# Graph network kernel: turns in one pass over the array, a turned score row, and a new written-out order of work

## The chip, the cores and the metric

The kernel runs on one core of one Trainium2 chip. The metric is the device time of one execution in microseconds (us), from the device's own clock; three runs of the kernel before are shown and their median counts. TensorE (PE) multiplies, VectorE (DVE), ScalarE (ACT) and GpSimd (POOL) work on vectors, SyncE (SP) issues transfers.

## The reference

Eight graphs of 1024 nodes with 128 features each (`x`: 8 x 1024 x 128, f32) and an adjacency matrix each (`adj`: 8 x 1024 x 1024, int32). Four layers follow one another, each on the layer-normed input, and each adds to `x`:

```python
h = relu(layernorm(x)); x = x + att0(h, adj)   # logits h W a12 (h W)^T + s1_i + s2_j, leaky relu, masked softmax, elu
h = relu(layernorm(x)); x = x + gru(h, adj)    # 3 steps: A^T (h weight[i]), then a GRU cell with h as its state
h = relu(layernorm(x)); x = x + att2(h, adj)   # logits s1_i + s2_j, masked softmax, elu
h = relu(layernorm(x)); x = x + att3(h, adj)   # the same with a leaky relu and biases
```

In att2 and att3 a logit is a sum of one number of the row's node (`s1`) and one of the column's node (`s2`), each a product of the node's features with a vector. The graphs don't depend on one another.

## The kernel before, in words

**Tiling.** Nodes lie on the 128 partitions, so a graph has T = 8 tiles of 128 nodes and H = 2 halves of four tiles. All graphs share two slots of buffers: graph k uses slot k mod 2, so graph k + 2 starts when graph k has left its buffers, and two graphs are under way at a time.

**An attention layer** of one graph: statistics (`stats`, `mean_var`, `rstd`, `shift`), normed rows (`h_nat`), their transposition on TensorE (`turn`, line 535), relu on the way out of PSUM (`hT`); values and `s1` by one product (`vals`, line 552, 129 columns per tile, `vals_out` copies them out); the row `s2` for all partitions by a product with a matrix whose 128 columns are one vector (`s2`, line 569, from `hT`). Then per tile of nodes `t`: `best` (DVE, line 879: logits plus mask, and the row's maximum), `less` (DVE), `leaky` (ACT, line 695; not in att2), `probs` (ACT exponential, line 702), `pturn` (line 590: eight transpositions of 128 x 128), `keep` (line 708 on ACT or 897 on DVE: out of PSUM into `turned`), `weigh` (line 601: eight f32 products of 129 columns, each recorded as two MATMULs), `mixed`, `elu`, `x`. att0 has `q` and `logits` instead of `s2`.

**The GRU layer**: three rounds of `gather` (line 618), `gate` (lines 525 to 527) and cell arithmetic; `back` (line 651) transposes the new state. All its products split a number into two F32R parts and have 512 columns.

**Transpositions** are `pe.transpose(out, tile, ident[:])` with f32 operands: the tile is the loaded weight, the identity moves. There are 1536 of `pturn`, 256 of `turn`, 192 of `back`.

**Order of work.** `order_of_work` writes out every engine's order while the program is built. It keeps a list of ready steps; a step's start is the latest of its engine's free time, its space in PSUM or SBUF, and its inputs' ends; the step with the earliest start goes next, and among equals the one with the higher rank. Where a step may run on ACT or on DVE, the one that ends it first by `COST` gets it. The rank is the longest path that lies ahead plus a lead for the graphs of slot 0:

```python
rank = {name: ahead[name] + (HEAD_START if name[1] % 2 == 0 else 0.0) for name in needs}   # HEAD_START = 130.0
```

**Setup** stands ahead of that order: all weights are awaited, PE and DVE make the derived weights one after the other (lines 478 to 509 and 741 to 789, 15 to 27 us), and then graph 0 starts. Raw weights lie in the adjacency buffer of slot 1, so the load of graph 1's adjacency waits for the setup's end (line 1036).

Of the kernel before, what the change touches and what calls it, by code (L numbers as in the profile page):

```python
# [14 lines left out]
P = 128  # L15
# [25 lines left out]
def build(nc, counts, x, adj, p0, p1, p2, p3, out):  # L41
# [7 lines left out]
    VW = D + 1  # L49
    CHUNK = 2  # L50
# [4 lines left out]
    with ExitStack() as ctx:  # L55
# [16 lines left out]
        scores = sb("scores", [P, SCORES, N])  # L72
        gru_hn = [sb(f"gru_hn{k}", [P, N]) for k in SLOTS] * PAIRS
# [6 lines left out]
        extra = [sb(f"extra{k}", [P, N]) for k in SLOTS] * PAIRS  # L80
# [4 lines left out]
        for k in SLOTS:  # L85
            at = (nc.sbuf_base + 31) // 32 * 32
            sb(f"part_place{k}", [P, 2 * N + 8])
            part_hi.append(nc.alloc_sbuf_tensor_at(f"part_hi{k}", [P, N], F32R, offset=at))
# [5 lines left out]
        sum_hi, vals, sum_lo, h_nat = [], [], [], []  # L94
        for k in SLOTS:
            at = (nc.sbuf_base + 31) // 32 * 32
            sb(f"vals_place{k}", [P, T * VW + 8])
            sum_hi.append(nc.alloc_sbuf_tensor_at(f"sum_hi{k}", [P, N], F32R, offset=at))
            vals.append(nc.alloc_sbuf_tensor_at(f"vals{k}", [P, T, VW], F32, offset=at))
# [4 lines left out]
        sum_hi, vals, sum_lo, h_nat = sum_hi * PAIRS, vals * PAIRS, sum_lo * PAIRS, h_nat * PAIRS  # L104
# [12 lines left out]
        ident = sb("ident", [P, P])  # L117

# [4 lines left out]
        w_vals = sb("w_vals", [P, 3, VW])  # L123
        bias3 = sb("bias3", [P, VW])
# [3 lines left out]
        v_s2 = sb("v_s2", [P, 2, P])  # L128
# [9 lines left out]
        weights = steps("weights_ready")  # L138
        setup_pe = steps("setup_products")
        loaded_w = sem("loaded_w")  # L140
# [9 lines left out]
        setup_at = [base + edge_bytes]  # L150

        def raw_tile(name, shape):
            tile = nc.alloc_sbuf_tensor_at(name, shape, F32, offset=setup_at[0])
            setup_at[0] += (4 * int(np.prod(shape[1:])) + 31) // 32 * 32
            return tile

        raw = {n: raw_tile(f"raw_{n}", s) for n, s in {
            "W0": [P, D], "W0T": [P, D], "a_12": [P, D], "a12WT": [P, D], "W2": [P, D], "W2T": [P, D], "W3": [P, D],
            "w_ih": [P, 3, D], "w_ihT": [P, 3 * D], "w_hh": [P, 3, D], "weight": [P, GRU_LAYERS, D], "weightT": [P, GRU_LAYERS, D],
            "a_1": [P, 1], "a_2": [P, 1], "a2": [P, 2], "ai_w": [P, 1], "aj_w": [P, 1], "aij": [P, 1],  # L160
            "W_b": [P, 1], "b_rep": [P, D], "aib": [P, 1], "ajb": [P, 1]}.items()}
# [5 lines left out]
        def everywhere(ap, n):  # L167
# [3 lines left out]
        loads = [  # L171
            (raw["W0"][:], p0["W"]), (raw["W2"][:], p2["W"]), (raw["W3"][:], p3["W_w"]), (raw["a_12"][:], p0["a_12"]),
            (raw["w_hh"][:], p1["w_hh"].rearrange("(g p) d -> p g d", p=P)), (raw["w_ih"][:], p1["w_ih"].rearrange("(g p) d -> p g d", p=P)),
            (raw["weight"][:], p1["weight"].rearrange("l d e -> d l e")),
            (w0_1[:], p0["W_1"]), (w_vals[:, 0, 0:D], p0["W_2"]), (w_vals[:, 1, 0:D], p2["W"]),
            (raw["a_1"][:], p0["a_1"]), (raw["a_2"][:], p0["a_2"]),
            (raw["ai_w"][:], p3["ai_w"].rearrange("o p -> p o")), (raw["aj_w"][:], p3["aj_w"].rearrange("o p -> p o")),
            (raw["W_b"][:], column(p3["W_b"])), (bias3[:, 0:D], everywhere(p3["W_b"], D)),
            (raw["aib"][:], everywhere(p3["ai_b"], 1)), (raw["ajb"][:], everywhere(p3["aj_b"], 1)),
        ]  # L180
        loads += [(raw["a2"][:, c:c + 1], p2["a"][c * P:(c + 1) * P, :]) for c in range(2)]
        for g in range(3):
            loads += [(b_ih[:, g:g + 1], column(p1["b_ih"][g * D:(g + 1) * D])), (b_hh[:, g:g + 1], column(p1["b_hh"][g * D:(g + 1) * D]))]
        N_LOADS = len(loads)
# [10 lines left out]
            "stats": {"DVE": 0.8}, "mean_var": {"DVE": 0.33}, "rstd": {"POOL": 2.0}, "shift": {"DVE": 0.2},  # L195
            "h_nat": {"ACT": 0.8, "DVE": 0.55}, "turn": {"PE": 0.44}, "hT": {"ACT": 0.5, "DVE": 0.6},
            "hT_split": {"DVE": 1.06}, "nat_split": {"DVE": 1.06}, "q": {"PE": 0.7}, "q_hi": {"ACT": 0.59}, "q_lo": {"DVE": 0.67},
            "vals": {"PE": 0.45}, "vals_out": {"ACT": 0.36, "DVE": 0.34}, "s1": {"DVE": 0.42}, "own": {"PE": 0.9}, "own_out": {"ACT": 0.52, "DVE": 0.6},
            "s2": {"PE": 1.75}, "logits": {"PE": 1.4}, "best": {"DVE": 1.26}, "less": {"DVE": 0.33}, "leaky": {"ACT": 1.06}, "probs": {"ACT": 1.05},
            "pturn": {"PE": 0.44}, "keep": {"ACT": 0.5, "DVE": 0.61}, "weigh": {"PE": 0.9}, "mixed": {"DVE": 0.6},  # L200
            "elu": {"ACT": 0.54}, "x": {"DVE": 1.33},
            "gather": {"PE": 0.93}, "sum_hi": {"ACT": 0.5, "DVE": 0.6}, "sum_lo": {"DVE": 0.61},
            "gate": {"PE": 1.4}, "gate_out": {"ACT": 0.64}, "r_n": {"DVE": 0.65}, "n_sum": {"DVE": 0.61}, "n": {"ACT": 0.68},
            "h_less_n": {"DVE": 0.61}, "z_part": {"DVE": 0.7}, "state": {"DVE": 0.66}, "state_hi": {"ACT": 0.65, "DVE": 0.45},
            "state_lo": {"DVE": 0.61, "POOL": 1.6}, "back": {"PE": 0.44}, "nat_hi": {"ACT": 0.5, "DVE": 0.6}, "nat_lo": {"DVE": 0.6},
# [3 lines left out]
        HEAD_START = 130.0  # L209
# [41 lines left out]
        def list_attention_steps(k, L):  # L251
            for g, r in enumerate(GROUPS):
                step("vals", k, L, g, after=[("hT", k, L, h) for h in sorted({t // TH for t in r})], takes=("bank", (k, L, "vals", g), 1), until=[("vals_out", k, L, g)])
                step("vals_out", k, L, g, after=[("vals", k, L, g)])
            step("s1", k, L, after=[("vals_out", k, L, g) for g in range(len(GROUPS))])
            if L == "att0":
                for h in range(H):
                    step("q", k, h, after=[("hT_split", k, L, h)], takes=("bank", (k, "q", h), 1), until=[("q_lo", k, h)])
                    step("q_hi", k, h, after=[("q", k, h)])
# [3 lines left out]
            else:  # L263
                step("s2", k, L, after=[("hT", k, L, h) for h in range(H)], takes=("bank", (k, L, "s2"), 2), until=[("best", k, L, t) for t in range(T)])
            for t in range(T):
                if L == "att0":
                    step("logits", k, t, after=[(s, k, h) for s in ("q_hi", "q_lo") for h in range(H)], takes=("bank", (k, "logits", t), 2), until=[("best", k, L, t)])
                step("best", k, L, t, after=[("logits", k, t) if L == "att0" else ("s2", k, L), ("mask", k, t)],
# [5 lines left out]
                for h in range(H):  # L274
                    step("pturn", k, L, t, h, after=[("probs", k, L, t)], takes=("bank", (k, L, "pturn", t, h), 1), until=[("keep", k, L, t, h)])
                    step("keep", k, L, t, h, after=[("pturn", k, L, t, h)], takes=("turned", (k, L, t), 1), until=[("weigh", k, L, t, i) for i in range(H)])
                    last = ("weigh", k, L, t, h - 1) if h else ("weigh", k, L, t - 1, H - 1) if t else None
                    step("weigh", k, L, t, h, after=[("keep", k, L, t, h), ("s1", k, L), last], takes=("bank", (k, L, "acc", t // 2), 1), until=[("mixed", k, L, t // 2)])
# [8 lines left out]
        def list_gru_steps(k):  # L287
            for h in range(H):
                step("nat_split", k, h, after=[("h_nat", k, "gru", t) for t in range(h * TH, (h + 1) * TH, 2)])
            for l in range(GRU_LAYERS):  # L290
# [10 lines left out]
                for h in range(H):  # L301
                    hidden = [("hT_split", k, "gru", h)] if l == 0 else [("state_lo", k, l - 1, h)]
                    for g in (2, 0, 1, 3):
                        after = hidden + ([("sum_lo", k, l, h)] if g != 2 else []) + ([("gate", k, l, h, 0), ("gate", k, l, h, 2)] if g == 3 else [])
                        step("gate", k, l, h, g, after=after, takes=("bank", (k, "gate", l, h, g), 1),
                             until=[("gate_out", k, l, h, g) if g < 3 else ("n_sum", k, l, h)])
                        if g < 3:
                            step("gate_out", k, l, h, g, after=[("gate", k, l, h, g)] + [("gather", k, l, i, PARTS - 1) for i in range(H)])
# [15 lines left out]

        for k in range(GRAPHS):
            list_steps(k)

        def order_of_work():
            def cost(name):
                if name[0] in ("mask", "edges") and name[1] >= 2:  # L330
# [52 lines left out]
            while ready:  # L383
                best = None
                for name in ready:
# [4 lines left out]
                    for e, c in cost(name).items():  # L390
                        at = max([space, free[e]] + [end[n] + (LATENCY[engine_of[n]] if engine_of[n] != e else 0.04) for n in needs[name]])
                        options.append((at + c, at, e, c))
                    fin, at, e, c = min(options)
# [82 lines left out]
        def _(pe):  # L476

            pe.wait_ge(*ident_ready.at("ident"))
            pe.wait_ge(loaded_w, 16 * N_LOADS)

            def tr(b, src):
                return pe.transpose(bank(b)[:, 0:P], src, ident[:])

            tr(0, raw["W0"][:]).then_inc(*setup_pe.done("W0T"))
            tr(1, raw["W3"][:]).then_inc(*setup_pe.done("W3"))
            tr(2, raw["W2"][:]).then_inc(*setup_pe.done("W2T"))
            for g in range(3):
                tr(3 + g, raw["w_hh"][:, g, :]).then_inc(*setup_pe.done("w_hh", g))
            pe.wait_ge(*weights.at("copies1"))
            for g in range(3):  # L490
                tr(3 + g, raw["w_ih"][:, g, :]).then_inc(*setup_pe.done("w_ih", g))
            for l in range(GRU_LAYERS):
                tr(l, raw["weight"][:, l, :]).then_inc(*setup_pe.done("weight", l))
            pe.wait_ge(*weights.at("copies2"))
            for l in range(GRU_LAYERS):
                pe.matmul(bank(l)[:, 0:3 * D], raw["weightT"][:, l, :], raw["w_ihT"][:], start=True, stop=True).then_inc(*setup_pe.done("wg_in", l))
            pe.matmul(bank(3)[:, 0:P], raw["a_12"][:], raw["W0T"][:], start=True, stop=True).then_inc(*setup_pe.done("a12W"))

# [593 lines left out]
```

## Time and profile before

| | us |
|---|---|
| median of 3 runs (1310.21 to 1313.65) | 1311.03 |
| the profiled execution's own time | 1313.26 |
| its span, first to last instruction | 1311.4 |
| granted TensorE clock, mean | 0.968 |
| PE busy, 7732 instructions | 1188.7 (91%) |
| PE weight load busy | 1040.7 (79%) |
| DVE busy | 989.5 (75%) |
| ACT busy | 794.3 (61%) |
| POOL busy | 490.7 (37%) |

An f32 product is two MATMUL records, a transposition or an F32R product one. A MATMUL's recorded duration contains its way through the array, of which the next one's covers a part: what one costs in a stream is the distance between starts, or the time of a merged piece in the chain of waits divided by its count.

### The profile page before, as it was taken

What the parts mean: (1) busy time and instruction counts of PE and PEld (TensorE: products, weight loads), DVE (VectorE), ACT (ScalarE), POOL (GpSimd) and SP (SyncE); (2) the same over time, 40 slices, a digit from 0 to 9 for tenths busy, and PEclk for the clock granted to TensorE, in tenths of its full rate; (3) what the DMA queues carried; (4) which work ended last, traced back from release to release, by engine and by line L of the source; (5) the groups of instructions that cost most, each with busy time, mean ns of one, the idle gap of its engine ahead of it and who ended that gap; (6) DMA issues with size and microseconds to landing.
All of it is one profiled execution on the core that took longest, in us unless ns stands there. A gap on an engine that the chain in (4) does not pass through costs nothing. (4 is left out here: it accounts for less than half of the span.)

```text
span 1311.4 us, 22710 instructions
## 1 busy us (share of the span) xinstructions
PE 1188.7 (91%) x7732; PEld 1040.7 (79%) x7732; DVE 989.5 (75%) x2600; ACT 794.3 (61%) x1141; POOL 490.7 (37%) x254
## 2 busy tenths in 40 slices
PE   2899989999989999999989998999989999978677
PEld 1688878878878988988768988888768888866567
DVE  4986587986678998867668998977667899654665
ACT  0666565766456887763447787774446788733347
POOL 5810012970011599951100299881100099000000
PEclk9899989999999999999989999999999999989788
DMA  7100300100330011000123001000030000000000
GB/s 252 71 1 1 127 3 1 31 3 3 126 127 3 2 33 33 1 1 1 45 85 129 1 17 49 2 1 1 1 128 1 2 17 25 9 1 0 1 0 17
DMA packets 30224, 44.53 MB, mean 34 GB/s; under 512 B 3360, under 2 KB 21920, under 8 KB 30112
## 3 DMA queue, kind: packets, MB, share of 16 engines
q1 hardware_dynamic: 27984, 42.54, 9.0%
q8 instruction: 66, 1.08, 0.3%
q10 hardware_dynamic: 2128, 0.53, 0.2%
q14 instruction: 46, 0.38, 0.1%
HBM read 38.87 MB, written 4.19 MB: 33 GB/s over the span
## 5 line engine op out<-in xcount | busy, mean ns | idle before, releaser
L601 PE MATMUL psum<-vals,turned 128*128 128x129 f32 x3072 | 402.8, 276 | 7.6 <-ACT turned L708 4.0
L601 PEld LDWEIGHTS psum<-vals,turned 128*128 128x128 f32 x3072 | 373.8, 192 | 17.3 <-issue 4.5
L879 DVE CUSTOM_DVE_ANT_0 scores<-psum,mask 128x1024 f32<-128x1024 f32 x192 | 232.5, 1217 | 38.4 <-PE psum L590 13.7
L590 PE MATMUL psum<-ident,scores 128*128 128x128 f32 x1536 | 223.4, 278 | 26.2 <-ACT scores L702 21.6
L1000 POOL TENSOR_SCALAR rstd<-mean_var 128x4 f32<-128x4 f32 x64 | 13.2, 207 | 591.1 <-DVE mean_var L812 568.3
L1008 POOL TENSOR_SCALAR mask<-adj_in 128x1024 bf16<-128x1024 int32 x56 | 205.4, 3669 | 61.2 <-DVE top L879 42.1
L702 ACT ACTIVATE scores<-scores,shift_by 128x1024 f32<-128x1024 f32 x192 | 217.1, 1145 | 15.7 <-DVE shift_by L889 10.2
L708 ACT ACTIVATE turned<-psum 128x512 f32<-128x512 f32 x275 | 159.2, 592 | 99.2 <-PE psum L590 96.0
L590 PEld LDWEIGHTS psum<-ident,scores 128*128 128x128 f32 x1536 | 182.1, 143 | 39.7 <-ACT scores L702 12.9
L1013 POOL TENSOR_SCALAR edges<-adj_in 128x1024 fp32r<-128x1024 int32 x51 | 187.1, 3690 | 0.6
L695 ACT ACTIVATE scores<-scores,s_col 128x1024 f32<-128x1024 f32 x128 | 146.3, 1148 | 36.2 <-DVE top L879 22.1
L618 PE MATMUL psum<-edges,part_hi 128*128 128x512 f32 x384 | 157.6, 410 | 2.7 <-issue 1.6
L618 PE MATMUL psum<-edges,part_lo 128*128 128x512 f32 x384 | 154.8, 403 | 0.0
L932 DVE TENSOR_TENSOR sum_lo<-psum,sum_hi 128x512 fp32r<-128x512 f32 x48 | 33.1, 689 | 110.7 <-ACT sum_hi L717 110.6
L717 ACT ACTIVATE sum_hi<-psum 128x512 fp32r<-128x512 f32 x46 | 27.4, 596 | 111.6 <-PE psum L618 111.6
L897 DVE COPY turned<-psum 128x512 f32<-128x512 f32 x109 | 74.4, 686 | 27.1 <-PE psum L590 25.9
L618 PEld LDWEIGHTS psum<-edges,part_hi 128*128 128x128 f32 x384 | 74.7, 194 | 21.8 <-issue 2.4
L618 PEld LDWEIGHTS psum<-edges,part_lo 128*128 128x128 f32 x384 | 74.5, 194 | 17.0
L669 ACT ACTIVATE h_nat<-xs,shift,rstd 128x128 f32<-128x128 f32 x110 | 47.8, 486 | 58.3 <-DVE shift L817 58.3
L1002 POOL TENSOR_TENSOR rstd<-rstd,minus_half 128x4 f32<-128x4 f32 x64 | 67.5, 1054 | 5.3
L535 PE MATMUL psum<-ident,h_nat 128*128 128x128 f32 x256 | 42.2, 292 | 28.2 <-DVE h_nat L825 15.7
L525 PE MATMUL psum<-hT_hi,wg_h_hi 128*128 128x512 f32 x144 | 61.6, 428 | 6.5 <-DVE hT_lo L836 2.2
(140 smaller groups left out, 1999.4 us busy)
## 6 DMA issues: line engine op xcount, KB each, us to landing
adj_in<-in_adj SPq DMA_DIRECT2D x32, 1024.0 KB, 9.1
xs<-in_x SPq DMA_DIRECT2D x16, 256.0 KB, 2.9
out_x<-h_nat SPq DMA_DIRECT2D x16, 256.0 KB, 2.6
raw_w_ih<-in_L_gnn_w_ih ACTq DMA_DIRECT2D x1, 192.0 KB, 4.3
raw_w_hh<-in_L_gnn_w_hh SPq DMA_DIRECT2D x1, 192.0 KB, 4.6
raw_weight<-in_L_gnn_weight SPq DMA_DIRECT2D x1, 192.0 KB, 4.9
raw_W<-in_L_gnn_W ACTq DMA_DIRECT2D x1, 64.0 KB, 2.8
raw_a<-in_L_gnn_a ACTq DMA_DIRECT2D x1, 64.0 KB, 3.4
```

The costliest lines, as they stand in the source:

```text
L525: pe.matmul(to, a_hi, b_hi, start=start, stop=False, skip_group_check=not group)
L590: m = pe.transpose(tile_of(to, i), tile_of(scores_of(k, L, t), h * TH + i), ident[:])
L601: m = pe.matmul(acc(k, L, t), tile_of(turned_of(k, L, t), i), vals[k][:, i, :], start=t % 2 == 0 and i == 0, stop=i == T - 1, skip_group_c ...
L618: m = pe.matmul(to, tile_of(part[k], t), edges[k][:, t, h * HALF:(h + 1) * HALF], start=t == 0 and part is part_hi, stop=t == T - 1 and pa ...
L695: act.activation(p, p, ACT.Prelu, bias=s1_col[k][:, t:t + 1], alpha=ALPHA).then_inc(*signal("leaky", k, L, t))
L702: act.activation(p, p, ACT.Exp, bias=shift_by[k][:, t:t + 1]).then_inc(*signal("probs", k, L, t))
L708: act.activation(half_of(turned_of(k, L, t), h), bank_of(k, L, "pturn", t, h), ACT.Copy).then_inc(*signal("keep", k, L, t, h))
L879: dve.tensor_tensor_reduce(scores_of(k, L, t), logit.rearrange("p b n -> p (b n)"), mask[k][:, t, :], 1.0, LOWEST, ALU.add, ALU.max, top[k ...
L897: dve.tensor_copy(half_of(turned_of(k, L, t), h), bank_of(k, L, "pturn", t, h)).then_inc(*signal("keep", k, L, t, h))
L1002: pool.tensor_tensor(r, r, tiles_of(minus_half, h), ALU.pow).then_inc(*signal("rstd", k, L, h))
L1008: pool.tensor_scalar(mask[k][:, t, :], adj_in[k][:, t, :], 0, MASKED, ALU.is_le, ALU.mult).then_inc(*signal("mask", k, t))
L1013: pool.tensor_scalar(edges[k][:, t, :], adj_in[k][:, t, :], 0, 0, ALU.is_equal, ALU.is_equal).then_inc(*signal("edges", k, t))
```

## The change

- **Turns.** `turn`, `pturn` and `back` go through `turn_over`: the same transposition with tile, identity and output seen as F32R. The buffers `scores`, `h_nat`, `extra`, `vals` get a second name of that type at the same address; POOL makes `ident_r` once.
- **s2.** The product that makes `s1` has a further column (CW = 130 for VW = 129) with `s2`. `vals_out` copies it out, and `s2` is eight turns of that column, read as 128 equal columns. It needs `vals_out` where it needed `hT`.
- **Planner.** Eight leads in place of one, a price on DVE, and some `COST` entries; `best` keeps to the order of tiles within a layer, `keep` and `weigh` get further entries among what the planner holds them for.
- **Setup** becomes steps of the same planner (`list_setup_steps`) beside graph 0's, its waits now stand at the first users, and raw weights lie in buffers that are used later, so no adjacency load waits for it. Two adjacency loads of graph 0 are issued by SP ahead of its weights; the loads are split into four that `g0` needs first (ACT's queue) and the rest over both queues.

```diff
+    CW = D + 2
-        HEAD_START = 130.0
+        HEAD_START = (163, -7, 67, 0, 87, -50, 10, -5)
+        DVE_PRICE = 0.5
-            "h_nat": {"ACT": 0.8, "DVE": 0.55}, "turn": {"PE": 0.44}, "hT": {"ACT": 0.5, "DVE": 0.6},
+            "h_nat": {"ACT": 0.8, "DVE": 0.6}, "turn": {"PE": 0.23}, "hT": {"ACT": 0.5, "DVE": 0.6},
...
-            rank = {name: ahead[name] + (HEAD_START if name[1] % 2 == 0 else 0.0) for name in needs}
-            free = {"PE": 27.0, "DVE": 27.0, "ACT": 10.0, "POOL": 3.0, "SP": 4.0}
+            rank = {name: ahead[name] + HEAD_START[0 if name[0].startswith("setup") else name[1]] for name in needs}
+            free = {"PE": 3.0, "DVE": 1.0, "ACT": 9.0, "POOL": 3.0, "SP": 0.7}
-                        options.append((at + c, at, e, c))
-                    fin, at, e, c = min(options)
+                        options.append((at + c + (DVE_PRICE * c if e == "DVE" else 0.0), at, e, c))
+                    _, at, e, c = min(options)
...
+            def turn_over(to, tile):
+                return pe.transpose(to.bitcast(F32R), tile, ident_r[:])
-                    m = pe.transpose(tile_of(to, t - h * TH), h_nat[k][:, t, :], ident[:])
+                    m = turn_over(tile_of(to, t - h * TH), h_nat_r[k][:, t, :])
...
-                for h in range(H):
-                    pe.wait_ge(*made("hT", k, L, h))
-                    m = pe.matmul(to[:, h, :], v_s2[:, ATT[L] - 1, :], half_of(extra[k], h), start=True, stop=True)
+                for g, r in enumerate(GROUPS):
+                    pe.wait_ge(*made("vals_out", k, L, g))
+                    for t in r:
+                        m = turn_over(tile_of(to[:, t // TH, :], t % TH), vals_r[k][:, t, VW:CW].broadcast_to([P, P]))
...
-                    m = pe.transpose(tile_of(to, i), tile_of(scores_of(k, L, t), h * TH + i), ident[:])
+                    m = turn_over(tile_of(to, i), tile_of(scores_r[:, place["scores", (k, L, t)][0], :], h * TH + i))
-                    m = pe.transpose(tile_of(to, i), tile_of(extra[k], h * TH + i), ident[:])
+                    m = turn_over(tile_of(to, i), tile_of(extra_r[k], h * TH + i))
...
-            pe.wait_ge(loaded_w, 16 * N_LOADS)
+            def setup(what, i=None):
+                if what == "W0T":
+                    pe.wait_ge(loaded_a, 16 * len(loads_a))
+                elif what in ("W3", "W2T", "w_hh", "w_ih", "weight"):
+                    pe.wait_ge(loaded_b, 16 * len(loads_b))
...
-                if k == 1 and c == 0:
-                    sp.wait_ge(*weights.at("all"))
```

## Rows read from the trace of the kernel before

**Rows 1.** Page, busy time: engine, us (share of the span), instructions.
```profile
PE 1188.7 (91%) x7732; PEld 1040.7 (79%) x7732; DVE 989.5 (75%) x2600; ACT 794.3 (61%) x1141; POOL 490.7 (37%) x254
```

**Rows 2.** Table by stage: stretch, length, busy PE, PEld, DVE, ACT, POOL, clock, DMA share, GB/s.
```profile
0.00:34.00 34.00, 8.98 (x36) 6.37 (x36) 14.02 (x57) 1.64 (x2) 17.67 (x15) 0.89 0.78 258
...
600.00:700.00 100.00, 93.21 (x419) 74.20 (x419) 65.94 (x139) 46.47 (x77) 8.29 (x9) 0.97 0.22 85
700.00:800.00 100.00, 95.37 (x798) 89.58 (x796) 92.19 (x284) 79.56 (x112) 56.60 (x29) 1.00 0.04 12
...
1000.00:1100.00 100.00, 95.55 (x783) 89.04 (x782) 91.86 (x274) 79.54 (x112) 52.40 (x27) 1.00 0.04 12
1100.00:1200.00 100.00, 88.10 (x535) 75.38 (x533) 61.97 (x150) 57.09 (x81) 18.35 (x10) 0.95 0.02 6
1200.00:1311.00 111.00, 80.21 (x524) 70.31 (x524) 65.92 (x176) 53.99 (x75) 4.87 (x8) 0.87 0.02 6
```

**Rows 3.** Groups by form: count, busy us, mean ns, idle before.
```profile
L590 PE MATMUL psum<-ident,scores 128*128 128x128 f32 x1536 | 223.4, 278 | 26.2 <-ACT scores L702 21.6 <-DVE turned L897 3.1 <-DVE gru_hn L944 1.1
...
L535 PE MATMUL psum<-ident,h_nat 128*128 128x128 f32 x256 | 42.2, 292 | 28.2 <-DVE h_nat L825 15.7 <-ACT h_nat L669 11.3 <-DVE h_nat L922 1.2
...
L569 PE MATMUL psum<-extra,v_s 128*128 128x512 f32 x64 | 33.2, 644 | 0.0
...
L651 PE MATMUL psum<-ident,extra 128*128 128x128 f32 x192 | 29.5, 289 | 17.8 <-DVE extra L957 17.8
```

**Rows 4.** Chain of waits, last layer: start, us, what.
```profile
1287.03 0.89 PE psum L601 x8
1287.92 0.44 PE psum L590 x4
```

**Rows 5.** Timeline of PE: start, us, line, operation, count.
```profile
602.96 0.39 PE L618 MATMUL psum<-edges,part_hi 128*128 128x512 f32 x1
603.19 0.40 PE L618 MATMUL psum<-edges,part_lo 128*128 128x512 f32 x1
...
721.00 1.88 PE L569 MATMUL psum<-extra,v_s 128*128 128x512 f32 x4
722.71 1.05 PE L601 MATMUL psum<-vals,turned 128*128 128x129 f32 x8
```

**Rows 6.** Timeline of the weight loads, two stretches.
```profile
24.30 0.30 PEld L503 LDWEIGHTS psum<-raw_ai_w,raw_W 128*128 128x128 f32 x2
24.52 0.30 PEld L504 LDWEIGHTS psum<-raw_aj_w,raw_W 128*128 128x128 f32 x2
...
602.21 0.20 PEld L535 LDWEIGHTS psum<-ident,h_nat 128*128 128x128 f32 x2 [0.60 <-DVE h_nat L825]
602.38 0.19 PEld L618 LDWEIGHTS psum<-edges,part_hi 128*128 128x128 f32 x1
602.49 0.19 PEld L618 LDWEIGHTS psum<-edges,part_lo 128*128 128x128 f32 x1
```

**Rows 7.** Weight loads of two lines from 1224 us on: durations min/median/max ns.
```profile
L601 PEld LDWEIGHTS psum<-vals,turned x256: 186/192/338, 1243.1 to 1305.4; 128*128 128x128 f32 x128
...
L590 PEld LDWEIGHTS psum<-ident,scores x128: 139/141/231, 1241.1 to 1303.5; 128*128 128x128 f32 x128
```

**Rows 8.** Transpositions (L590) alone, by stretch: PE busy (count).
```profile
600.00:700.00 100.00, 0.76 (x6) 0.97 0.22 85
700.00:800.00 100.00, 32.97 (x236) 1.00 0.04 12
```

**Rows 9.** Waits up to 60 us: who waited for what, us in total, times, longest.
```profile
PE psum L482 <- DMA b_ih<-in_L_gnn_b_ih: 14.8, 1, 14.8
...
PE psum L535 <- ACT h_nat L669: 9.2, 1, 9.2
```

**Rows 10.** Timeline of DVE and of SP's queue.
```profile
47.89 1.23 DVE L879 CUSTOM_DVE_ANT_0 scores<-psum,mask 128x1024 f32<-128x1024 f32 x1 [0.34 <-PE psum L527]
...
1093.99 214.98 SPq L1047 DMA_DIRECT2D out_x<-h_nat  x5
```

More of the change, by code:

```diff
@@ L117, in build @@
         ident = sb("ident", [P, P])
+        ident_r = sb("ident_r", [P, P], F32R)
         def parts(name, shape):
@@ L252, in list_attention_steps @@
             for g, r in enumerate(GROUPS):
-                step("vals", k, L, g, after=[("hT", k, L, h) for h in sorted({t // TH for t in r})], takes=("bank", (k, L, "vals", g), 1), until=[("vals_out", k, L, g)])
+                weights = [("setup_out", "v0")] if L == "att0" else [("setup_out", "v23"), ("setup_out", "W3")]
+                step("vals", k, L, g, after=[("hT", k, L, h) for h in sorted({t // TH for t in r})] + weights, takes=("bank", (k, L, "vals", g), 1), until=[("vals_out", k, L, g)])
                 step("vals_out", k, L, g, after=[("vals", k, L, g)])
@@ L257, in list_attention_steps @@
                 for h in range(H):
-                    step("q", k, h, after=[("hT_split", k, L, h)], takes=("bank", (k, "q", h), 1), until=[("q_lo", k, h)])
-                    step("q_hi", k, h, after=[("q", k, h)])
+                    step("q", k, h, after=[("hT_split", k, L, h), ("setup_out", "g0")], takes=("bank", (k, "q", h), 1), until=[("q_lo", k, h)])
+                    step("q_hi", k, h, after=[("q", k, h), ("setup_out", "v0"), ("setup_out", "v23")])
                     step("q_lo", k, h, after=[("q_hi", k, h)])
@@ L263, in list_attention_steps @@
             else:
-                step("s2", k, L, after=[("hT", k, L, h) for h in range(H)], takes=("bank", (k, L, "s2"), 2), until=[("best", k, L, t) for t in range(T)])
+                step("s2", k, L, after=[("vals_out", k, L, g) for g in range(len(GROUPS))], takes=("bank", (k, L, "s2"), 2), until=[("best", k, L, t) for t in range(T)])
             for t in range(T):
@@ L275, in list_attention_steps @@
                     step("pturn", k, L, t, h, after=[("probs", k, L, t)], takes=("bank", (k, L, "pturn", t, h), 1), until=[("keep", k, L, t, h)])
-                    step("keep", k, L, t, h, after=[("pturn", k, L, t, h)], takes=("turned", (k, L, t), 1), until=[("weigh", k, L, t, i) for i in range(H)])
+                    step("keep", k, L, t, h, after=[("pturn", k, L, t, h), ("keep", k, L, t - 1, 0) if t else None], takes=("turned", (k, L, t), 1), until=[("weigh", k, L, t, i) for i in range(H)])
                     last = ("weigh", k, L, t, h - 1) if h else ("weigh", k, L, t - 1, H - 1) if t else None
-                    step("weigh", k, L, t, h, after=[("keep", k, L, t, h), ("s1", k, L), last], takes=("bank", (k, L, "acc", t // 2), 1), until=[("mixed", k, L, t // 2)])
+                    step("weigh", k, L, t, h, after=[("keep", k, L, t, h), ("s1", k, L), last] + [("own_out", k, i) for i in range(H) if L == "att0"], takes=("bank", (k, L, "acc", t // 2), 1), until=[("mixed", k, L, t // 2)])
             for g, r in enumerate(GROUPS):
@@ L545, in do_vals @@
             def do_vals(k, L, g):
+                if k < 2 and g == 0:
+                    pe.wait_ge(loaded_b, 16 * len(loads_b))
+                    for what in (("v0",) if L == "att0" else ("v23", "W3")):
+                        pe.wait_ge(*made("setup_out", what))
                 take(k, L, "vals", g)
@@ L720, in gate_out @@
                 act.wait_ge(*made("gate", k, l, h, g))
+                if k < 2 and l == 0:
+                    act.wait_ge(*made("setup_out", "bias"))
+                    for i in range(GRU_LAYERS):
+                        act.wait_ge(*made("setup_out", "wg_in", i))
                 if g < 2:
@@ L1049, in _ @@
             do = {"load_x": load_x, "load_adj": load_adj, "store": store}
-            early = [("load_x", 0, h) for h in range(H)]
-            for what, *at in early:
+            for what, *at in EARLY:
                 do[what](*at)
-            for dst, src in loads[0::2]:
-                sp.dma_start(dst, src).then_inc(loaded_w, 16)
+            for dst, src in loads_b[1::2]:
+                sp.dma_start(dst, src).then_inc(loaded_b, 16)
             for what, *at in order["SP"]:
-                if (what, *at) not in early:
+                if (what, *at) not in EARLY:
                     do[what](*at)
```

292 lines of the change are left out of this document (176 added, 116 removed).

## The prediction

> **What bounds the kernel now.** I read the busy times of the page first [rows 1]: PE is busy 91% of the span, DVE 75%, ACT 61%. A modelled PE time is no proof, so the table by stage is next [rows 2]. It shows three kinds of stretch. In the GRU stretch 600 to 700 PE is at 93% while DVE has 66% and ACT 46%: PE bounds it alone. In 700 to 800 two graphs are in att2 and att3 at once: PE 95%, DVE 92%, ACT 80%; PE ends it, but DVE is right behind. At both edges PE has gaps: 9 of 34 us at the start, 80 of 111 at the end, with DVE at 59% there. So PE work is worth its time in the middle only as far as DVE and ACT can follow.
>
> What a turn costs is read in the chain [rows 4]: four turns take 0.44 us, so 0.11 us each, and eight records of `weigh` 0.89 us, 0.11 each. The 278 ns of the group [rows 3] are the way through the array and not the pace.
>
> **The change part by part.**
>
> *Turns.* 1536 + 256 + 192 = 1984 of them [rows 3], 0.11 us each, 218 us of PE. As F32R both halves of a turn must be fast. The moving half: F32R products of 512 columns start 0.23 us apart [rows 5], so 128 columns take 0.058. The loading half: two weight loads of turns are over in 0.20 us though each lasts 0.14 [rows 6, 7], so the second starts 0.06 after the first. Both point to 0.058 per turn, a saving of 0.052 x 1984 = 103 us of PE work. The trace has no F32R operation narrower than 512 columns, so this is a reading across widths. The bounds: 0 saved, if a turn in F32R loads its weights as an F32R product does, 0.11 us from one load to the next (602.38 and 602.49) [rows 6], and a loss, if narrow F32R columns go slower (rivals). I take 0.058, since the load of a turn already is faster than the load of a product (141 against 192 ns) [rows 7], and that is the turn's property, not the number format's.
>
> The Trainium skill, "TensorE: Matmul & The Clock Gate", section "LDWEIGHTS (loading the stationary operand)", speaks against this: a weight load takes its columns divided by 1.2 GHz, which for 128 is 107 ns. By that rule the load would bind and the 103 us would be 0. The trace agrees for F32R products (0.11) and not for turns (0.06). The same page's section "Back-to-back issue gap" gives 81 ns for load and product pairs of 128 columns in a sustained stream. By that rule the turns would save 58 us, not 103; here the F32R stream has 512 columns only, so no row decides it.
>
> *s2.* Now 64 records of 512 columns, four per layer of a graph [rows 3]. Four take 722.71 - 721.00 = 1.71 us [rows 5]. After: eight turns, 0.46. Saved 1.25 x 16 = 20 us of PE. With turns at 0.11 it is 0.83 x 16 = 13. It now waits for `vals_out`, a PE to ACT or DVE hop later; in the middle the other graph covers it, in the last two layers it shows with about 1 us. The 130th column is nothing.
>
> *Setup.* PE waits 14.8 us for the last weight and then, after the setup, another 9.2 us for the first normed rows [rows 9]; the first `best` starts at 47.9 us [rows 10], and PE works 9 of the first 34 us [rows 2]. After, statistics, turns and masks of graph 0 go ahead of and beside the setup, and graph 1 can load at once. What remains as a wait is the weights' landing, since `vals` of att0 and `q_hi` wait for the second group: 14.8 us, perhaps some us more with 2 MB of adjacency issued ahead of them. Then g0 is near. PE's real work begins at about 18 and not at 34.7 us: 17 us saved. Bounds 5 (DVE, 14 us busy in this stretch, gets setup and graph work in an unlucky order) and 25 (nothing of setup on the path).
>
> *Leads, the end.* In 1100 to 1200 PE has 88.1, in 1200 to 1311 80.2, where the full stage before has 95.5 [rows 2]: 7.4 + (0.955 - 0.723) x 111 = 33 us of gap more than in the middle. Much of it is one graph alone, whose chain from `stats` to the first `probs` nobody covers: the five last stores are spread over 215 us [rows 10]. With the last pair nearly even, two graphs are there until the end. The last elu, `x` and store stay, and the two graphs end in attention together, where DVE has 92% already. I take 19 us, bounds 5 and 28.
>
> *ACT preferred.* Moves copies (109 `keep` of 384 on DVE, and `h_nat`, `hT`, `vals_out`) from DVE to ACT. In the stage 700 to 800 DVE and ACT have 92.2 + 79.6 = 171.8 us of work in 100 [rows 2]; PE there has 236 turns of scores [rows 8] and about 36 others, 272 x 0.052 = 14, and three s2, 4: 18 us saved. The stage would shrink to 82, which DVE and ACT can't: evenly shared and 95% busy they need 90.4. So 8 us of such a stage come back, x 3 stages of this kind (400 to 500, 700 to 800, 1000 to 1100) = 25 us. Bounds: 0, if the leads lay attention of one graph beside the GRU of the other, where DVE and ACT idle (66 and 46%); 40, if they reach 90% only. Without the preference this term would be larger: DVE alone at 92% would hold the stage at about 95. I take 25, since nothing in the trace shows how the new leads lay the stages.
>
> *Rest.* The clock: half level in 3% of the span now (0.968); PE with more gaps will meet it a little more often. In stage 700 to 800 the clock is 1.00 with 236 turns, so turns don't lower it. With the later s2, +4 us. Planner prices, order of `best`, moved waits: their steps wait in program order for the same things, 0.
>
> *Sum*, on the profiled execution's 1313.3 us (span 1311.4 and 1.9 around it): 1313.3 - 103 - 20 - 17 - 19 + 25 + 4 = 1183. This execution stands 2.2 us above the median of the runs, so 1181 as a median.
>
> **The rivals.**
>
> *A. The load of the weights binds a turn (0.11 us stays).* For: every F32R load in the trace is the slow kind [rows 6], and products of a single column run 0.11 us apart (four records, 24.30 to 24.52 for two), so loads do bind somewhere. Against: turns' loads at 0.06. Time: 1311 - 13 - 17 - 19 = 1262, nothing given back. 8%.
>
> *B. Slower than before: narrow F32R turns go at the pace of a full-precision product.* A product of 128 x 129 in f32 takes two records of 0.11, 0.22 us [rows 4], four passes. If F32R with 128 columns falls back to such passes, the price lies on the path of PE in every stage. With p us per turn the time is 1311 - 36 (edges) - 27 (old s2) - 218 (old turns) + 2112 p = 1030 + 2112 p; it decides from p = 0.133 on, and at 0.22 it is about 1495. For: no narrow F32R record exists. Against: nothing in the F32R products here pays a fixed cost per instruction above 0.02 us (0.233 against 512 columns at 2.4 GHz, 0.213). 5%.
>
> *C. The leads mix the stages.* GRU stretches have 34 us of DVE and 54 us of ACT free per 100, attention ones 8 and 20 [rows 2]. If the leads put two graphs half a round apart, nothing is given back, and PE's gaps in the middle shrink: 1311 - 103 - 20 - 17 - 24 = 1147. For: eight free numbers where there was one. Against: graphs of a slot can't overlap, so the distance in a pair is carried on, and the even last pair pulls against it. 20%.
>
> *D. DVE and ACT become the bound.* Given back 40 and not 25, ACT above 90% in attention because the preference sends it every copy, head and end worth 5 each: 1311 - 103 - 20 - 5 - 5 + 40 + 5 = 1223. For: the sum of 171.8. Against: 1784 us of both together over a span of 1181 is 76% each. 20%.
>
> **How the numbers follow.** The forecast 1181 has 47%, with a range of its own from 1158 to 1205; A 8%, B 5%, C 20%, D 20%. The range 1138 to 1238 holds the forecast, C and D with a little left out of each end, and leaves out A and B. The measurement tells from no change what is over 0.3%, 4 us. Faster by more: all but B and a small part of A: 94%; within: 2%; slower: 4%.
>
> **What would show it.** Four turns at 0.23 in the chain and timeline, weight loads of turns 0.06 apart: the first step. If MATMULs of turns start 0.11 apart, A; 0.2, B. `s2` as eight turns in 0.46 us. First `best` at about 25 us and not 48. In attention stages DVE and ACT both near 90% with PE in the eighties: the give-back; if PE stays at 95% everywhere, C. PE over 90% in the last 100 us up to the last chain: the even pair. The forecast is wrong if PE's busy sum falls by less than 80 us, or if PE falls by that and the span doesn't because DVE or ACT is over 95% busy. PE, DVE and ACT should be at about 88, 78 and 73% of the span.

## The result and the profile after

The changed kernel takes 1248.27 us in the median (4 runs, 1245.28 to 1250.82), the kernel before 1310.89 (4 runs). The ratio is 0.9517, 95% interval 0.9505 to 0.9528: faster by 4.8%, 62.6 us. I had forecast 130, and the time lies 10 us above my range.

The page of the changed kernel, its busy times (span 1245.6 us):

```profile
PE 1136.1 (91%) x7796; PEld 1013.0 (81%) x7796; DVE 955.7 (77%) x2509; ACT 831.6 (67%) x1236; POOL 489.0 (39%) x251
```

Against [rows 1] PE's busy sum falls by 53 us, not by more than 100. DVE loses 34 us and ACT gains 37, as meant. By my own sign, a busy sum that falls by less than 80, the forecast is wrong. PE is at 91% of the span as before and still the busiest engine.

The chain of waits of the changed kernel in its last layer (start, us, what), which answers [rows 4]; `weigh` is now L665 and every turn L538:

```profile
1215.19 0.63 PE psum L538 x8
1215.82 0.96 PE psum L665 x8
```

Eight turns take 0.63 us, 0.08 each and not 0.058. And the eight records of `weigh` behind them take 0.96 where they took 0.89 before: something of a turn's gain is lost where the turns hand over to a product. (The chain counts from end to end. From start to start the loss falls on the last turn: four turns take 0.38 us, not 4 x 0.088, and the eight records 0.89.) The timeline of the same stage shows a whole round of four turns and eight records:

```profile
1212.42 0.54 PE L538 MATMUL psum<-ident_r,scores_r 128*128 128x128 f32 x4
1212.80 1.13 PE L665 MATMUL psum<-vals,turned 128*128 128x129 f32 x8
1213.69 0.54 PE L538 MATMUL psum<-ident_r,scores_r 128*128 128x128 f32 x4
```

1213.69 - 1212.42 = 1.27 us a round; before it was 0.44 + 0.89 = 1.33 [rows 4].

The table by stage of the changed kernel (stretch, length, busy PE, PEld, DVE, ACT, POOL, clock, DMA share, GB/s), against [rows 2]:

```profile
0.00:34.00 34.00, 13.94 (x73) 12.20 (x73) 17.86 (x58) 8.02 (x15) 17.88 (x16) 0.95 0.91 311
100.00:1100.00 1000.00, 932.89 (x6323) 829.59 (x6321) 767.01 (x1971) 676.50 (x1006) 432.20 (x205) 0.97 0.09 33
1100.00:1200.00 100.00, 94.22 (x720) 85.50 (x720) 80.56 (x242) 72.50 (x116) 11.47 (x17) 1.00 0.01 1
1200.00:1245.60 45.60, 37.20 (x337) 36.36 (x335) 34.70 (x90) 36.10 (x48) 1.07 (x2) 0.93 0.08 24
```

The middle of the kernel before, for comparison:

```profile
100.00:1100.00 1000.00, 952.03 (x6267) 837.12 (x6266) 788.79 (x2067) 639.73 (x924) 416.33 (x207) 0.99 0.09 33
```

PE has 94% in 1100 to 1200 us, where before the last 211 us had 88 and 72%: the end is filled. The middle isn't as full as it was: PE is without work for 67 of these 1000 us, before for 48. No stretch of 100 us in the whole table has DVE over 82%; before, three had 91 to 92. At the start PE has 14 of 34 us of work instead of 9, but the first `best` hardly comes sooner than in [rows 10]:

```profile
45.10 1.22 DVE L958 CUSTOM_DVE_ANT_0 scores<-psum,mask 128x1024 f32<-128x1024 f32 x1 [1.38 <-PE psum L545]
```

### The profile page after: what moved, and what is told of

It is laid out like the page before. It is cut to its first block, busy times and chain, and to the rows that moved or that the text cites. A ratio compares the mean times of both kernels' runs of the same rounds, so it can differ in the third digit from the quotient of the medians.

```text
span 1245.6 us, 22912 instructions
## 1 busy us (share of the span) xinstructions
PE 1136.1 (91%) x7796; PEld 1013.0 (81%) x7796; DVE 955.7 (77%) x2509; ACT 831.6 (67%) x1236; POOL 489.0 (39%) x251
## 4 chain that ended last, share of the span: by engine, by line
PE 71%; DVE 14%; issue 7%; ACT 6%; SPq 1%; DMA 1%; DVEq 0%; POOL 0%; ACTq 0%
PE psum L665 24%; PE psum L682 14%; PE psum L538 10%; PE psum L543 7%; PE psum L545 6%; PE psum L544 6%; PE psum L615 3%; DVE scores L958 3%; ACT turned L781 1%; DVE gru_r L1032 1%; ACT scores L775 1%; DVE stats L885 1%; ACT h_nat L739 1%; PE psum L623 1%; SPq L1132 1%
## 5 line engine op out<-in xcount | busy, mean ns | idle before, releaser
L665 PE MATMUL psum<-vals,turned 128*128 128x129 f32 x3072 | 424.2, 285 | 16.9 <-ACT turned L781 10.9
L665 PEld LDWEIGHTS psum<-vals,turned 128*128 128x128 f32 x3072 | 384.6, 196 | 29.3 <-ACT turned L781 8.4
L1089 POOL TENSOR_SCALAR mask<-adj_in 128x1024 bf16<-128x1024 int32 x53 | 196.7, 3711 | 70.6 <-DVE top L958 63.9
L781 ACT ACTIVATE turned<-psum 128x512 f32<-128x512 f32 x309 | 174.9, 593 | 65.2 <-PE psum L538 63.8
L538 PE MATMUL psum<-ident_r,scores_r 128*128 128x128 f32 x1536 | 183.4, 258 | 20.9 <-ACT scores L775 14.2
L1094 POOL TENSOR_SCALAR edges<-adj_in 128x1024 fp32r<-128x1024 int32 x52 | 194.0, 3745 | 8.0 <-DVE mask L872 7.1
L538 PEld LDWEIGHTS psum<-ident_r,scores_r 128*128 128x128 f32 x1536 | 155.6, 143 | 28.2 <-ACT scores L775 11.1
L543 PE MATMUL psum<-hT_hi,wg_h_hi 128*128 128x512 f32 x144 | 62.1, 431 | 17.5 <-DVE hT_lo L915 8.0
L739 ACT ACTIVATE h_nat<-xs,shift,rstd 128x128 f32<-128x128 f32 x128 | 55.2, 486 | 25.2 <-DVE shift L896 25.1
L543 PE MATMUL psum<-hT_hi,part_hi 128*128 128x512 f32 x128 | 56.0, 437 | 10.2 <-DVE wg_in_lo L841 3.7
L976 DVE COPY turned<-psum 128x512 f32<-128x512 f32 x75 | 51.3, 686 | 13.6 <-PE psum L538 13.2
```

The source lines that it names most:

```text
L538: return pe.transpose(to.bitcast(F32R), tile, ident_r[:])
L543: pe.matmul(to, a_hi, b_hi, start=start, stop=False, skip_group_check=not group)
L665: m = pe.matmul(acc(k, L, t), tile_of(turned_of(k, L, t), i), vals[k][:, i, 0:VW], start=t % 2 == 0 and i == 0, stop=i == T - 1, skip_grou ...
L781: act.activation(half_of(turned_of(k, L, t), h), bank_of(k, L, "pturn", t, h), ACT.Copy).then_inc(*signal("keep", k, L, t, h))
L1089: pool.tensor_scalar(mask[k][:, t, :], adj_in[k][:, t, :], 0, MASKED, ALU.is_le, ALU.mult).then_inc(*signal("mask", k, t))
L1094: pool.tensor_scalar(edges[k][:, t, :], adj_in[k][:, t, :], 0, 0, ALU.is_equal, ALU.is_equal).then_inc(*signal("edges", k, t))
```

## The experiments

Times are medians of 4 runs beside 7 of the kernel before on the same chip (medians 1311.0 to 1311.8 us); intervals are of the ratio to it.

**turn_bench** (one run). The changed kernel, with a block on the identity ahead of all work of TensorE. It begins with 48 turns in f32, which this excerpt leaves out: five of them are under way in the microsecond from 2 to 3 and twelve in that from 8 to 9, so what follows them runs at the fast pace.

```diff
+            for _ in range(24):
+                pe.transpose(bank(6)[:, 0:P].bitcast(F32R), ident_r[:], ident_r[:])          # L527
+            for _ in range(24):
+                pe.transpose(bank(6)[0:64, 0:P].bitcast(F32R), ident_r[:, 0:64], ident_r[:]) # L529
+            for _ in range(24):
+                pe.matmul(bank(6)[:, 0:P], ident_r[:], ident_r[:], start=True, stop=True)    # L531
+            for _ in range(24):
+                pe.matmul(bank(6)[:, 0:64], ident_r[:], ident_r[:, 0:64], start=True, stop=True)  # L533
```

> The changed kernel with a block of operations on the identity ahead of everything on TensorE, each form in a row, to read their pace. In the changed trace a turn in a row starts 0.085 us after the one before, not 0.058. Theory (the weights' load and the handing over bind the pair): a turn whose tile has 64 columns, so half the load and the same 128 moving columns, goes faster than 0.085, near 0.06; an F32R product of 128 columns goes at 0.11 (its slower load binds) and does so with 64 moving columns too; four turns between f32 products cost about 0.36 us, since the load of the first product, 0.11, does not fit under a turn. Rival (the moving side binds, F32R turns move at less than a column per cycle): the turn with half a load stays at 0.085, and four turns between products cost 0.34 or less. Rival 2 (pace from waits in the kernel, not of the operation): turns in this block go at 0.058.

Behind these stand 12 f32 products (L535, two records each), six rounds of four F32R turns (L538) and four f32 products (L540), and six of four f32 turns (L543) and four f32 products (L545). The timeline of PE in that block (start, us of the whole piece, line, count):

```profile
9.62 2.27 PE L527 MATMUL psum<-ident_r 128*128 128x128 f32 x24
11.73 1.61 PE L529 MATMUL psum<-ident_r 128*64 128x128 f32 x24
13.17 2.84 PE L531 MATMUL psum<-ident_r 128*128 128x128 f32 x24
15.85 2.81 PE L533 MATMUL psum<-ident_r 128*128 128x64 f32 x24
18.50 2.92 PE L535 MATMUL psum<-ident 128*128 128x128 f32 x24
21.18 0.55 PE L538 MATMUL psum<-ident_r 128*128 128x128 f32 x4
21.56 1.13 PE L540 MATMUL psum<-ident 128*128 128x128 f32 x8
22.44 0.54 PE L538 MATMUL psum<-ident_r 128*128 128x128 f32 x4
...
28.81 0.60 PE L543 MATMUL psum<-ident 128*128 128x128 f32 x4
...
30.14 0.60 PE L543 MATMUL psum<-ident 128*128 128x128 f32 x4
```

From start to start, divided by 24: a one-pass turn 2.11 / 24 = 0.088 us. With half the weight load and the same 128 moving columns 1.44 / 24 = 0.060. So the moving side could do 0.06, and the load side holds a whole turn at 0.088: the theory holds, both rivals fall. One thing is left open: a tile of 64 columns also gives only 64 rows of output, and the bench doesn't separate that from the load. F32R products put out 128 rows at 0.058 us per 128 columns [rows 5], which speaks against the output. The F32R product is at 0.112 with 128 moving columns and at 0.110 with 64: its load binds too. A round of four turns and four f32 products is 22.44 - 21.18 = 1.26 us with one-pass turns and 30.14 - 28.81 = 1.33 with f32 ones. 0.07 us for four turns is 0.0175 a turn, a third of my 0.052. From the first of four one-pass turns to the product it is 0.38 us, where the theory had 0.36. (The block puts the rest of this kernel later; its 1264.68 us say nothing on the change.)

**turns_f32.** The changed kernel, all turns f32 again, same order.

```diff
-                return pe.transpose(to.bitcast(F32R), tile, ident_r[:])
+                return pe.transpose(to, tile.bitcast(F32), ident[:])
```

> The changed kernel with all its turns in f32 again (the s2 row too), same written-out order. Theory (a one-pass turn saves 0.018 to 0.024 us and not 0.052): 2112 turns x 0.02 = 42 us, so about 1290 us. Rival (the turns saved their 103 us, and another part of the change lost 50): over 1340 us. Rival 2 (turns hidden, the 62 us came from leads and setup): within 5 us of the changed kernel, 1248.

1273.74 us (0.9689 to 0.9732). The fast turns are worth 25.5 us in the changed kernel, less than the 42 I expected. PE's busy sum is 1172.9 us here and 1136.1 in the changed kernel, 36.8 less, as 2112 x 0.0175 = 37 says; but PE's idle time is 11.6 us longer with the fast turns, and that much isn't seen in the time. It is 37 us ahead of the kernel before with no fast turn in it.

**turns_only.** The kernel before with the second names of the buffers, `ident_r`, and:

```diff
-                    m = pe.transpose(tile_of(to, i), tile_of(scores_of(k, L, t), h * TH + i), ident[:])
+                    m = turn_over(tile_of(to, i), tile_of(scores_r[:, place["scores", (k, L, t)][0], :], h * TH + i))
```

(`turn` and `back` likewise.) 

> The kernel before with its turns in F32R and nothing else, same order and prices as before. Theory: 1984 turns x 0.02 = 40 us, so about 1272. Rival (the turns save 103 us where the order stands still): 1215. Rival 2 (order written for slow turns leaves no room): 1300 or more.

1294.96 us (0.9857 to 0.9890): 16 us, between the theory and its second rival. PE's busy sum falls by 29.7 us (1188.7 to 1159.0) and its idle time grows by 13.7. In this order, written for another price, half of the bench's 35 us is seen. In the stage 700 to 800 PE falls from 95.4 to 93.0% while DVE rises to 93.5 and ACT to 81.5.

In both pairs of runs the kernel with the fast turns also has the lower granted clock: 0.966 against 0.977 in the changed kernel, 0.962 against 0.968 in the old one. The two levels in the rows are 1.0 and 0.5, so by an estimate from these means it is at the lower level for 26 and 14 us more, which would cost up to 13 and 7 us of PE's work. No run takes this apart from the longer waits.

**leads_old** has `HEAD_START = (130, 0) * 4` in the changed kernel. 

> The changed kernel with the old lead (130 us for the graphs of slot 0, none for the others). Theory (eight leads and the even last pair bring what I gave to the end, 15 to 20 us): 1265. Rival (the leads were chosen for turns at 0.058 and bring nothing at their real price): 1245 to 1252. Rival 2: the old lead is the better one, under 1243.

1299.75 us (0.9889 to 0.9921): 51.5 us slower than the changed kernel, far beyond the expectation. Its stage table from 1100 us on shows where:

```profile
1100.00:1200.00 100.00, 85.74 (x461) 70.22 (x461) 54.49 (x124) 49.23 (x71) 8.17 (x6) 0.91 0.01 3
```

The last graph is alone again: DVE 54 and ACT 49%, PE under 86% and at a granted clock of 0.91, where the changed kernel has 94.2 at 1.00. SP's queue tells for how long: the last graph but one is stored at 1100 us, the last at 1287 to 1292.

**leads_only.** The kernel before with the eight leads.

```diff
-        HEAD_START = 130.0
+        HEAD_START = (163, -7, 67, 0, 87, -50, 10, -5)
-            rank = {name: ahead[name] + (HEAD_START if name[1] % 2 == 0 else 0.0) for name in needs}
+            rank = {name: ahead[name] + HEAD_START[name[1]] for name in needs}
```

> The kernel before with the eight leads and nothing else: f32 turns, old setup, old s2, no price on DVE. Theory (the leads are the larger part of the change and work by themselves, since undoing them in the changed kernel cost 51 us): 1262 to 1275. Rival (they fit only the order that the other edits make): 1295 or more.

1293.68 us (0.9853 to 0.9898): 18 us, next to the rival's 1295 and far from the theory. The same numbers that are worth 51 us in the changed kernel are worth 18 here.

**even_end.** The same edit with `(130, 0, 130, 0, 130, 0, 10, -5)`. 

> The kernel before with the last pair's leads 10 and -5 and all others as before. Theory (the end alone is worth the 19 us I gave it, and the other leads nothing by themselves): 1290 to 1296. Rival (an even last pair needs pairs ahead of it that end together; here they don't, and the pair's work is only laid differently): 1305 or more.

1281.64 us (0.9737 to 0.9785): 29 us, more than the theory's 15 to 21 and more than all eight leads bring in this kernel. A graph has two stores. SP's queue (start, us, count) shows those of the last two graphs, here and then in the kernel before, where the piece of five in [rows 10] is taken apart by narrower windows:

```profile
1247.04 31.03 SPq L1047 DMA_DIRECT2D out_x<-h_nat  x4
...
1108.86 12.98 SPq L1047 DMA_DIRECT2D out_x<-h_nat  x2
1302.81 6.17 SPq L1047 DMA_DIRECT2D out_x<-h_nat  x2
```

Before, the last graph is alone from 1122 us to the end, 187 us. Here the last two end within 31 us, in leads_only also within 31, and in the changed kernel within 28:

```profile
1214.87 28.31 SPq L1126 DMA_DIRECT2D out_x<-h_nat  x4
```

**tail_uneven.** The changed kernel with the last two leads 130 and 0. 

> The changed kernel with the leads of the last pair 130 and 0 in place of 10 and -5, the other six as changed. Theory (the leads' 51 us come from the end, where an uneven last pair leaves one graph alone): 1290 to 1315. Rival (they come from how the pairs before are laid against each other in the middle): 1248 to 1260.

1333.82 us (1.0149 to 1.0189), slower than before the change. Theory right and the price above it: 86 us, more than undoing all leads (51).

```profile
1100.00:1200.00 100.00, 76.44 (x498) 67.41 (x498) 60.11 (x148) 55.57 (x79) 52.54 (x22) 0.90 0.04 11
```

PE is at 76% of this stretch and its clock at 0.90. The stores say why it costs more than the old lead: graph 6 is stored by 1069 us, but graph 7 needs the slot of graph 5, which isn't stored until 1115 and 1120, and ends at 1328. So only one graph is under way for some 260 us, against 187 in the kernel before and 192 in leads_old. The last lead of 130 makes graph 6 overtake graph 5, whose own lead of -50 stands for an even last pair: the six leads ahead and the last two belong together in the changed kernel. (In the kernel before, even_end changes the last two alone and gains.)

**price_off** has `DVE_PRICE = 0.0`. 

> The changed kernel with no price on DVE, so that ACT isn't preferred. Theory (DVE relieved is worth some us, as DVE and ACT are both under 80% in the changed trace): 1250 to 1262. Rival (the preference is what lets the attention stages shrink): 1270 or more. Rival 2: nothing, 1245 to 1250.

1257.00 us (0.9573 to 0.9602): the preference for ACT is worth 8.7 us, as the theory had it. Its DVE is at 88.6% in the fullest stretch, and leads_old, with the preference and the old lead, has 88.7; the changed kernel with both has 81.9.

**s2_product.** The changed kernel with the old product for the s2 row.

```diff
-                        m = turn_over(tile_of(to[:, t // TH, :], t % TH), vals_r[k][:, t, VW:CW].broadcast_to([P, P]))
+                    m = pe.matmul(to[:, h, :], v_s2[:, ATT[L] - 1, :], half_of(extra[k], h), start=True, stop=True)
```

> The changed kernel with the s2 row as the old product again (two f32 products of 512 columns, 1.71 us, in place of eight turns of about 0.09, 0.7), same order. Theory (PE work on a path that PE bounds, 16 x 1.0 = 16 us, most of it seen): 1258 to 1266. Rival (it hides behind the other graph, or the wait for hT instead of vals_out gives it back): 1246 to 1253.

1260.63 us (0.9603 to 0.9632): the turned row is worth 12.4 us; the later wait for `vals_out` doesn't show.

**landed_only** and **costs_true**. The planner is told what the runs showed.

```diff
-        LANDED = {("setup", "W0T"): 5.5, ("load_adj", 0, 0): 2.5, ("load_adj", 0, 2): 8.0}
-        LANDED |= {name: 13.0 for ...}
+        LANDED = {("setup", "W0T"): 10.2, ("load_adj", 0, 0): 6.5, ("load_adj", 0, 2): 8.0}
+        LANDED |= {name: 18.3 for ...}
```

costs_true has in `COST` also 0.37 for `turn`, `pturn` and `back` in place of 0.23, and 0.7 for `s2` in place of 0.46.

> The changed kernel with only the landing times in the planner as measured (10.2, 6.5 and 18.3 us in place of 5.5, 2.5 and 13.0). Theory (at the head DVE and PE run setup and masks before graph 0's logits, because the order believes in earlier weights): first logits some us earlier, 1238 to 1246. Rival (the head's loss is taken up later): 1246 to 1252.

> The changed kernel with the measured prices and landings in the planner (0.37 for four turns, 0.70 for s2, 18.3 and 10.2 us) and the change's own leads. Theory (the leads must be sought for the prices: prices alone bring little or harm, prices and leads together brought 33 us): 1240 to 1255. Rival (the prices alone bring the 33 us): 1212 to 1222.

1238.69 us (0.9435 to 0.9463) and 1236.09 (0.9414 to 0.9451). The landing times alone bring 9.6 us; the first `best` starts at 39.7 us instead of 45.1, which is 5.4 of them, and the rest isn't placed. The prices of the turns add 2.6 more by the medians, but the two versions' runs overlap (1237.80 to 1240.52 and 1234.64 to 1239.99), so this isn't shown. costs_true came out better than its theory said, by the head.

**costs_measured** is costs_true with leads sought for these prices, by the end of the plan that the planner itself computes: `(196, -11, 64, -4, 69, -53, 7, -8)`. 

> The changed kernel with the planner told what the runs showed: four turns 0.37 us and not 0.23, s2 0.70 and not 0.46, weights of the second group landed at 18.3 us and not 13.0, those of the first at 10.2; with leads sought for these prices (196, -11, 64, -4, 69, -53, 7, -8). Theory (part of what was missing is an order written for turns that TensorE can't do): 1225 to 1240. Rival (the order doesn't care about the price of a turn): 1245 to 1252.

1215.01 us (0.9225 to 0.9293), 33 us faster than the changed kernel and below the expectation: the best version here, 7.4% ahead of the kernel before. 21 of the 33 us come with the leads. No run has these leads with the old prices, so it isn't shown that they gain because they were sought for the right ones: other leads might have gained too. Its last full stretch, 1100 to 1200 us, has DVE 88 and ACT 88% beside PE 93 and its weight loads 90: here all four are well used at once.

## Why the prediction was wrong

The span fell by 65.8 us: PE's busy sum by 52.6 and its idle time by 13.2. The tables by stage and the pages give each term of my sum its measured size:

| term | forecast | measured in PE's time, us |
|---|---|---|
| turns | -103 | busy sum -36.8 (turns_f32 against the changed kernel) |
| s2 | -20 | busy sum -10.7 (s2_product against the changed kernel) |
| rest of the busy sum | 0 | -5.1, not placed |
| setup | -17 | idle in the first 100 us -3.4 |
| leads, end | -19 | idle from 1100 us on -28.9 |
| given back in the middle | +25 | idle in 100 to 1100 us +19.1 |
| later s2, clock | +4 | not taken apart from the rows above |

The first row is 66 us short, as much as the whole miss. That the others are short and over by amounts that cancel is luck.

**Turns (forecast 103 us, measured 16 to 25): the step that failed.** I read the pace of the load side from two weight loads of a turn whose second begins 0.06 us after the first [rows 6]. That pair stands behind 0.60 us of idle, as its own row says. In a stream the bench has 0.088 from turn to turn, though its moving side could do 0.060: a load there doesn't go as fast as the second one after a pause. My reading is that behind a pause it finds a free place to go to and in a stream has to wait for one; the runs show the two paces, not the reason. The rows of the f32 stream couldn't show it, because a turn there takes 0.11 as a whole and a load of 0.088 fits under it. The Trainium skill, "TensorE: Matmul & The Clock Gate", section "Back-to-back issue gap", has 81 ns for pairs of load and product with 128 columns; the bench's 0.088 and the chain's 0.08 stand near it. I cited that rule and priced it, and let the row of an idle array win.

The second part of the same step: I priced a turn among turns. A turn stands in a group before a product whose load takes 0.11 us [rows 6]; in the changed trace some 200 of about 330 groups have four turns, the others mostly eight to sixteen. Under an f32 turn of 0.11 that load fits, under a one-pass turn it doesn't. So a group of four saves 0.07 us and not the 0.088 that their own pace gives (4 x (0.11 - 0.088)).

How much of PE's gain is seen in the time I had about right in size and wrong in proportion. I had given back 25 of 103 us. Of 37 by the bench 11.5 were given back in the changed kernel, and of 35 in the old order 18.

**s2 (20, measured 12.4).** The direction and the hiding of the later wait were right; eight turns cost about 0.7 us and not 0.46, which makes 16, and some of it hides.

**Setup (17, measured about 3 at the first `best`).** The second group of weights landed 3.7 us later than before (18.5 against 14.8 [rows 9]). That I had allowed for. What I hadn't: the order was written for weights at 13 us. With q's parts ready at 28.6 us, TensorE stood in program order behind turns and products of the GRU's weights, and those behind masks and edges on DVE (29.4 to 33.5 and 35.2 to 39.2 us); the first logits began at 42.0. The timeline of the changed kernel:

```profile
33.91 0.88 PE L558 MATMUL psum<-ident,raw_w_hh 128*128 128x128 f32 x3 [4.70 <-DVE raw_w_ihT L861]
...
42.05 0.76 PE L543 MATMUL psum<-hT_hi,part_hi 128*128 128x512 f32 x1 [3.74 <-DVE wg_in_lo L841]
```

Behind these two waits the clock was low: its granted level is 0.50 from 42.0 to 47.4 us, and the logits' products start 0.43 us apart there and not 0.23, so the first `best` has by an estimate another 1.2 us to wait (six products). In landed_only they start at 36.7 us, and from the second on 0.23 apart. My lower bound, 5 us for an unlucky order of DVE, named the cause. Telling the planner the landing times recovered 9.6 us (landed_only). No run has the old setup in the changed kernel, so the setup's share of the whole is known only from this stretch.

**Leads and end (19, measured 29 alone, 51 within the change).** The mechanism was right, two graphs until the end, and undersized: the time in which the last graph is alone went from 187 us to 28 at most. I took the gap from PE's busy share only. A lone graph also costs the clock (0.87 in the last 111 us [rows 2], 0.93 in the last 46 now). My rival C, a better lay of the stages, came half true. In the changed trace no stretch has DVE at 91 or 92% any more, for which it took the leads and the preference for ACT together (88.6 and 88.7 with one of them). But C said that PE's gaps in the middle shrink, and they grew.

**Given back to DVE and ACT (25, measured 19).** No engine but PE is over 82% busy in any stretch of 100 us, and PE still waits 66 us for others in 100 to 1100 us, 37 of them for ACT; before it was 47, 17 for ACT. The term was worked out for turns at 0.058 and for engines that are full. With turns that gain a third of that, it came out nearly as large, so its size was luck: the waits grew long before another engine was full (turns_only has 14 us of them in the old order).

**The clock (with the later s2, 4).** I wrote that PE with more gaps would meet the low level a little more often, and put it at 3% of the span before. With levels of 1.0 and 0.5, a mean of 0.968 is 6%, about 84 us. The stage tables show it moving: at the end from about 39 us to 6, in the middle from 26 to 62. What the even end gave back, the middle lost, and the mean stayed (0.968 and 0.966).

**ACT preferred** moved the work as said, 8.7 us.

The single undoings (25.5, 12.4, 8.7, 51.5) sum to 98 us and the whole change is 62.6: they overlap. My reading is that each also takes the order away from what its leads were sought for; leads_only (18) against leads_old (51.5) fits it.

Rival A, the load of the weights binds a turn, was the nearest: the load does bind, at 0.088 and not at the product's 0.11. Its 1262 us were 14 from the truth, with the cause half right and some luck: it had 17 us for the setup and nothing given back.

Still open: how the 51 us of the leads divide between the end and the middle, since every attempt to change one alone changed the other; how much of what the fast turns didn't bring went to waits and how much to the clock; and why a full load of a turn takes 0.088 in a stream and 0.06 from an idle array, which the bench bounds but doesn't open up.

## What to carry to other kernels

The pace of TensorE in a stream of small operations was here the larger of load and moving side, and the next operation's load counted as well: price a whole round as it stands in the kernel, and take no row from behind an idle stretch. If an order is written out from a table of prices, a change of a price is a change of order: measure the new price and the landing times first, put them in, and seek the leads for them (here 33 us together: 10 from the landing times, 21 with the new leads). When two streams of work share a core, look first at whether both last until the end, which the times of the last stores show; a piece of several stores has to be taken apart for that.

## What the runs showed of the hardware

- An F32R turn of 128 x 128 in a stream: 0.088 us, an f32 one 0.11; with a tile of 64 columns, an F32R turn takes 0.060. An F32R product of 128 x 128 is no faster than one record of an f32 one (0.112 each), and with 64 moving columns it takes 0.110.
- Behind a group of one-pass turns a product's first step is late: its load of 0.11 us isn't covered, eight records take 0.96 us instead of 0.89.
- tail_uneven: a lone graph has TensorE at a granted clock of 0.90 in a stretch where the even version has 1.00.
- The changed kernel with fast turns has a mean granted clock of 0.966, with f32 turns 0.977.
